# Reordering the start of a pipelined attention and expert kernel across its engines

## What was changed

- ScalarE's 12 shifts of the very first group come at the head of step 0 of body 0, ahead of stage A of block 1, instead of in steps 1 and 2.
- In body -1 the second and third pair of q and k products (`qk2`, `qk3`) move from steps 15 and 20 to steps 22 and 23.
- The input of block 1 is loaded ahead of the first expert chunks, and GpSimd takes its differences ahead of the expert weights.
- The pattern's limit (`softmax_limit`, split off `softmax_power`) comes behind the quotient, two steps later, as long as no expert tile runs; afterwards it stays in its step.
- GpSimd's scaling of V moves from ahead of the scaling in step 7 to step 8; VectorE's copy of V (`values`) moves from step 9 to step 12. `c_top` moves from the head of step 14 to step 13.

```diff
@@ misc_jobs
+                if k < 0:
+                    A = {at: A[at] for at in A if at < 15} | {22: ("qk2", a_qk_lin, 2), 23: ("qk3", a_qk_lin, 3)}
@@ sync
+            load_x(1)
             load_chunk(0)
             load_chunk(1)
...
-                    if t == 9 and runs(k + 2):
+                    if t == 9 and k >= 0 and runs(k + 2):
                         load_x(k + 2)
@@ scalar
+            def shift(b, g, first, n):
+
+                sc.wait_ge(*b_front.at(b, NF * g + B_NEG))
+                if first == 0:
+                    sc.wait_ge(*b_front.at(b, NF * (g - 2) + B_R))
+                shifted, scores = ai[(g + b) % 2], sint[(g + b) % 2]
+                for i in range(first, first + n):
+                    last = S.activation(shifted[:, i, :], scores[:, i, :], ACT.Relu, bias=nmax[:, i:i + 1])
+                if first + n == UNITS:
+                    last.then_inc(b_sub.sem, 1)
...
+                    if k == 0 and t == 0:
+                        shift(0, 0, 0, UNITS)
                     for name, b, _, _ in misc_jobs(k, t):
...
+                            if b + g > 0:
+                                shift(b, g, part * n, n)
@@ gpsimd
+            def v_pool(b):
+                ...
                 for t in range(STEPS):
-                    if t == 7 and runs(k):
-                        ...
                     if t % 8 == 7:
                         for b, g in front_at(k, t):
                             pool.wait_ge(*b_back.at(b, NB * g + B_RS4))
...
+                    if t == 8 and runs(k):
+                        v_pool(k)
-                    if t == 20 and runs(k + 2):
+                    if t == 20 and k >= 0 and runs(k + 2):
                         differences(k + 2)
...
                         if k == -1:
                             pool.wait_ge(*a_split.at(0, 1))
+                            differences(1)
                             expert_weights()
@@ vector
-                ve.wait_ge(*b_back.at(b, NB * g - 1))
+                ve.wait_ge(*b_back.at(b, NB * g - 2))
...
-                    if t == 14 and runs(k - 1):
-                        c_top(k - 1)
...
-                    if t == 9 and runs(k):
+                    if t == 12 and runs(k):
                         values(k, par)
+                    if t == 13 and runs(k - 1):
+                        c_top(k - 1)
                     for part, when, at in ((softmax_max, 0, front_at), (softmax_power, 2, back_at),
                                            (softmax_quotient, 4, front_at), (softmax_exp, 6, front_at)):
                         if t % 8 == when and t != 16:
                             for b, g in at(k, t):
                                 part(b, g)
+                    if t % 8 == (4 if ffn_at(k, t)[0] < 0 else 2):
+                        for b, g in back_at(k, t):
+                            softmax_limit(b, g)
```

More of the change, by code:

```diff
@@ L921, in projection_weights, with row @@
                 assert n_prep[0] == POOL_DONE, n_prep[0]
+            def v_pool(b):
+                def row(j):
+                    return vrow[:, j, :].unsqueeze(1).to_broadcast([128, 4, C])
+                pool.wait_ge(*a_v_act.at(b, 1))
+                G.tensor_tensor(vf[:], vf[:], row(0), ALU.mult).then_inc(a_v_lin.sem, 1)
+                pool.wait_ge(*a_v_lin.at(b, 0))
+                G.tensor_tensor(vf[:], vf[:], row(1), ALU.add).then_inc(a_v_lin.sem, 1)
+                pool.wait_ge(*a_v_lin.at(b, 1))
+                pool.wait_ge(*a_v_dve.at(b - 1))
+                G.tensor_scalar(v8[:], vf[:], 1.0, 1.0, ALU.mult, ALU.mult).then_inc(a_v_lin.sem, 1)
             def body(k, par):
                 for t in range(STEPS):
-                    if t == 7 and runs(k):
[L927 to L935, removed]
                     if t % 8 == 7:
@@ L1178, in softmax_power, with softmax_limit @@
                 last.then_inc(sem, 1)
+            def softmax_limit(b, g):
+                f = NB * g
+                sem = b_back.sem
                 ve.wait_ge(*b_back.at(b, f + B_T6))
```

## The program it belongs to

```python
h = tok(x, w)                       # pairs of tokens: sum(softmax(pair @ w) * pair), 375 -> 187 tokens
h = h + attn(layernorm(h), ...)     # 12 heads of 16, integer fake quantization
h = h + ffn(layernorm(h), ...)      # 16 experts, top 4, computed densely

# attention, per head
h = fq_act(x @ fq_weight(w_qkv).T + b_qkv, s_a1)
attn = log_int_softmax(fq_act(q @ k.T * Dh ** -0.5, s_attn))
o = fq_act(attn @ v, s_a2)
out = fq_act(o @ fq_weight(w_proj).T + b_proj, s_a3)

# log_int_softmax: x_int less its row maximum, clamped; q = floor(x_int / x0_int), r the rest;
# exp_int = floor((r * (r + b_int) + c_int) * 2 ** (30 - q)); the output is 2 ** -round_log2(sum / exp_int)

# ffn, every expert on every token
h = swiglu(t @ w1[e] + b1[e]); y = h @ w2[e] + b2[e]; out = sum_e weight[e] * y
```

## Baseline

| | |
|---|---|
| median of 3 runs | 554.05 us |
| profiled execution | 553.19 us, span of the slowest core 551.4 us |
| busy share of PE / DVE / ACT / POOL | 72 / 75 / 66 / 28% |
| 43 to 74 us: DVE / ACT busy, of 31.00 | 20.16 / 18.88 us, PE clock 0.61 |
| 74 to 98 us: DVE / ACT busy, of 24.00 | 21.38 / 18.13 us, PE clock 0.50 |
| 98 to 123 us: DVE / ACT busy, of 25.00 | 20.64 / 22.72 us, PE clock 0.50 |
| 123 to 149 us: DVE / ACT busy, of 26.00 | 24.31 / 23.31 us, PE clock 0.50 |
| 149 to 176 us: DVE / ACT busy, of 27.00 | 24.81 / 14.42 us, PE clock 0.50 |
| 200 to 250 us: PE / DVE / ACT busy, of 50.00 | 48.81 / 44.21 / 44.05 us, PE clock 0.98 |

### Profiler output for the unedited kernel

The page is one execution under the profiler, slowest core; times in us unless marked ns, Lnnn a source line. Parts: engine busy times, 40 slices in busy tenths (PEclk is TensorE's granted clock), DMA queues, the critical chain, the costliest instruction groups (busy, mean ns, idle before and its releaser), DMA issues.

```text
span 551.4 us, 7413 instructions; the slowest of 8 cores (545.7 to 551.4 us)
## 1 busy us (share of the span) xinstructions
PE 398.3 (72%) x2340; PEld 257.9 (47%) x2340; DVE 416.0 (75%) x657; ACT 361.2 (66%) x770; POOL 154.9 (28%) x175
## 2 busy tenths in 40 slices
PE   1456225156431879998869998985988996999996
PEld 0223112023211446665546665653656765667775
DVE  4712898979998798979977999799899845554442
ACT  1056587989773788886747979783685754545552
POOL 1072373544856040307051111335020403100000
PEclk9986655555555879999779999987999999799999
DMA  4606134052402054131200443312055260054310
GB/s 132 137 22 214 42 88 126 18 142 75 124 1 44 2 130 100 59 89 41 57 2 17 125 112 85 75 43 44 5 127 120 68 136 0 2 116 136 76 40 22
DMA packets 52722, 41.26 MB, mean 75 GB/s; under 512 B 33802, under 2 KB 50122, under 8 KB 52554
## 3 DMA queue, kind: packets, MB, share of 16 engines
q1 hardware_dynamic: 51628, 40.54, 29.9%
q10 hardware_dynamic: 1056, 0.26, 0.2%
HBM read 32.42 MB, written 1.28 MB: 61 GB/s over the span
## 4 chain that ended last, share of the span: by engine, by line
DVE 39%; PE 25%; ACT 16%; issue 9%; DMA 6%; POOL 4%; SPq 1%; ACTq 0%; DVEq 0%; POOLq 0%
PE bank L626 13%; PE bank L655 8%; DVE ee L1145 6%; DVE rsum L1153 5%; ACT ai L804 4%; DVE uring L1264 3%; DVE rmax L1119 3%; DVE q L1017 3%; ACT ee L818 2%; DVE pat L1173 2%; ACT sint L834 1%; DVE th L1017 1%; DVE pf L1017 1%; POOL crstd L962 1%; DMA res<-recip 1%
## 5 line engine op out<-in xcount | busy, mean ns | idle before, releaser
L655 PE MATMUL bank<-w,uring 128*128 128x192 f32 x576 | 113.7, 337 | 0.0
L626 PE MATMUL bank<-tT,w1h 128*128 128x384 f16 x384 | 99.0, 341 | 9.2 <-ACT uring L706 8.2
L655 PEld LDWEIGHTS bank<-w,uring 128*128 128x128 f32 x576 | 100.5, 197 | 7.0 <-issue 0.9
L626 PE MATMUL bank<-tT,w1l 128*128 128x384 f16 x384 | 97.5, 337 | 0.0
L941 POOL TENSOR_SCALAR ee<-ee,rs 128x187 f32<-128x187 f32 x96 | 49.8, 537 | 128.5 <-DVE rs L1157 128.5
L1268 DVE SCALAR_TENSOR_TENSOR uring<-lring,uring 128x384 f32<-128x384 f32 x96 | 55.1, 574 | 24.3 <-ACT lring L793 16.2
L706 ACT ACTIVATE uring<-bank 128x384 f32<-128x384 f32 x96 | 46.5, 484 | 38.8 <-PE bank L626 38.5
L626 PE MATMUL bank<-tT,w1hR 128*128 128x384 f16 x192 | 64.8, 338 | 0.0
L791 ACT ACTIVATE lring<-bank 128x384 f32<-128x384 f32 x96 | 46.9, 488 | 27.3 <-PE bank L626 21.4
L804 ACT ACTIVATE ai<-sint,nmax 128x187 f16<-128x187 int8 x144 | 51.5, 438 | 3.2 <-DVE nmax L1017 3.2
L793 ACT ACTIVATE lring<-lring 128x384 f32<-128x384 f32 x96 | 50.2, 523 | 3.0
(11 more groups left out here) (172 smaller groups left out, 726.6 us busy)
## 6 DMA issues: line engine op xcount, KB each, us to landing
lring<-w_rows SPq DMA_DIRECT2D x96, 96.0 KB, 3.0
wring<-w_rows SPq DMA_DIRECT2D x96, 96.0 KB, 2.9
lring<-in_w SPq DMA_DIRECT2D x4, 768.0 KB, 4.8
uring<-in_w SPq DMA_DIRECT2D x4, 768.0 KB, 5.0
w<-in_w SPq DMA_DIRECT2D x1, 2304.0 KB, 10.5
x<-in_x SPq DMA_DIRECT2D x8, 192.0 KB
ee<-in_wqk SPq DMA_DIRECT2D x1, 960.0 KB, 7.8
out<-res SPq DMA_DIRECT2D x8, 96.0 KB
```

Of the source, the lines that this page charges most:

```text
L626: last = mm(ps[:, 0:COLS], w[:, col:col + 128], T[:, j, :], start=n == 0, stop=n == 4)
L655: last = mm(o, slot_cols(u[t3 % RING][:, :], s), w2[:, t3, :], start=False, stop=t3 == TILES - 1, skip_group_check=True)
```

## A guess before measuring

The first 181 us were bound by a chain alternating between VectorE and ScalarE, with TensorE and VectorE nearly full behind 200 us. Terms -5.5 + 1 + 2 = -2.5, with V work about -3, gave 551.0 us, range 546.5 to 554.8.

## Measured

Slower: a run takes 1.3% more time than it did.

The changed kernel took 561.9 us (median of 4 runs, 560.93 to 562.57) against 554.37 us for the kernel before (4 runs): a ratio of 1.0129, with a 95% interval of 1.0099 to 1.0159. It is slower by about 7.5 us. A gain of 3 us was forecast. The slowest core of its profiled execution has a span of 560.8 us. All ratios here leave out the executions in which the cores of one die ran some per cent longer than the others.

A forecast was written before the change was run, and what follows sets the result against it.

The forecast's parts named there:

- The price at the first expert tile: Fifth group: late V product ahead of the first expert product moves it from 181.00 to 186; 2 us charged.
- The slack of 3 us: First expert tile: ScalarE not ready before 184, though the product began at 181.00, so only 2 us charged.
- the end of the chain: Fifth group: quotient about 4 us, limit 1.55, transpose 5 to 6, behind about 175, give 186.
- V's move: Prologue: some V work taken off the path, turning the sum from -2.5 to about -3 us.
- The price in the earlier groups: Groups before the fifth: pattern transposed about 4 us later, V product ahead of scores; slip of perhaps 1 us.
- The limit bought next to nothing: Ahead of each quotient: 1.55 us freed, counted as nothing because ScalarE, 22.72 of 25 us busy, sets the pace from 98 us.
- The gain of the first group: First softmax group: quotient near 50 instead of 57.01; exponential gains about 5.5 us, as ScalarE's stage A work remains.
- The other side: Late transposes hold TensorE at four groups and the first expert product, 2 us each: 556 us; slower 0.13.

## Review

### Why the prediction was wrong

**The main cause.** The change made the kernel 1.3% slower, 561.9 against 554.37 us, because the pattern's limit was put behind the quotient. The transpose waits for the limit, TensorE's product with V waits for the transpose, and TensorE takes that product ahead of the first expert product. With the limit alone put back the changed kernel took 555.17 us, a ratio of 1.0005 to the kernel before; the late limit alone, added to the kernel before, took 562.35 us, a ratio of 1.0109. The shifts at the head, the sooner input and the later q and k products together are no loss: the changed kernel with limit and V's work both put back took 553.31 us, a ratio of 0.9955.

**The sum, term by term.** The prediction took 5.5 us for the first group, about half a microsecond for V's work, and charged 1 us for the late limit in the earlier groups and 2 us at the first expert tile: a gain of 3. The ratios of four kernels, each with one part more, give the measured terms:

| what the kernel has of the change | ratio | this part, us | forecast, us |
|---|---|---|---|
| all but the late limit and V's new place | 0.9955 | -2.5 | -5.5 |
| and V's new place | 1.0005 | +2.8 | about -0.5 |
| and the late limit in the groups before the fifth | 1.0057 | +2.9 | +1 |
| and the late limit in the fifth, all of the change | 1.0129 | +4.0 | +2 |

Each ratio has an interval of about 0.3% either way, so no term is known to better than some 2 us; by the medians the second and third are 1.9 and 2.6 us. The terms depend on their order: with the limit late, V's place and the rest of the change made no difference (562.55 us with V put back).

**The price at the first expert tile was seen, and sized wrong.** The prediction worked out that the first expert product would slip from 181.00 to 186 on the slowest core, and charged only 2 us, since ScalarE would not be ready before 184 anyway. The slack of 3 us was right: the product can be read about 1.8 us behind its start (189.86 to 191.68 in the changed kernel), and in the kernel before, ScalarE ended the load of its activation table at 185.67 and started its first expert activation at 185.69, though the product stood at 181.00. In the changed kernel the product slipped by 8.9 us and the activation by 6.0, from 185.69 to 191.68, of which ScalarE waited 4.90. The step that failed is the end of the chain, 189.86 and not 186, so that 6 us were left on the slowest cores instead of 2:

- The quotient started at 177.77, not at 175 (176.79 before), which is 2.8 us, and took 5.1 us and not 4, since its last operation took 2.40 us there, as it had before the change, where the first group's takes 1.33. The V product itself, 0.7 us ahead of the expert product, was not counted. Limit and transpose were sized rightly or a little long: 1.54 and 4.8 us for 1.55 and 5 to 6.
- V moved on GpSimd kept that start from coming sooner. Limit and V's copy were off VectorE's way to the projection, 1.55 and 2.30 us, and yet the projection's first operation stood at 166.06 for 165.91, because two operations took 4.59 and 3.24 us beside GpSimd instead of 1.33 and 1.76. V's copy then stood right ahead of the quotient, for 0.93 us. The prediction had counted V's move as a small gain. It is a loss of its own: 555.17 us with it and 553.31 without, once the limit is back.
- Behind the activation the exponential waited on VectorE too: 194.28 for 188.28.

The limit put back in this one group gave 557.79 us, 4.1 us less. With the product with V moved behind the first expert tile's products instead, and the pattern as late as before, the first expert product stood at 181.79 and the kernel had a ratio of 1.008 for 1.0129.

**The price in the earlier groups was put at 1 us and was about 2.6.** That is the difference between 557.79 us (limit back in the last group only) and 555.17 us (back in all). TensorE's waits for the pattern there were 11.72, 6.75 and 5.75 us, where they had been 5.30, 2.08 and 0.40; with the limit put back alone they were 9.30, 3.01 and 0.35. In the fourth group the product with V stood ahead of the second half of the next block's V on TensorE, so ScalarE waited 5.04 us for it.

**The limit bought next to nothing.** It was counted as nothing, since ScalarE sets the pace from 98 us on. In the fourth group that holds: VectorE, relieved of the limit, waits 3.18 us for ScalarE's shifts before the quotient, and the stretch from the third maximum to the fourth is 0.6 us shorter than with the limit put back. But the reading rests on one window, 98 to 123 us. From 149 to 176 us VectorE was the fuller engine, busy 24.81 of 27 us against 14.42, and there the late limit did bring the projection nearer: 12.5 us behind the fifth maximum, where it stood 14.0 us behind it with the limit put back. That 1.4 us was lost again at the wait for the pattern.

**The gain of the first group was sized too large.** Forecast was 5.5 us for the exponential. It started at 60.27 instead of 63.80 on the slowest cores, 3.5 us, 1.4 of which the maximum itself had gained; in the mean of the cores it is 2.7 us. The quotient came 8.1 us sooner (48.90 for 57.01), so the shifts at the head did what they were to do, but stage A of the next block then set the pace: TensorE's f32 products for it ran from 50.05 to 56.06 in pairs of about 1.0 us, and VectorE waited 3.78 us for the tanh behind them. In the kernel before they took 0.59 us a pair on its slowest core, though 1.01 on six of the eight. No run tests that account. At the second group's maximum the mean gain of the cores is 4.7 us with the whole change, and 3.0 us with limit and V put back.

**The other side was named.** The strongest way to lose had been put as the late transposes holding TensorE at each group and at the first expert tile, with 556 us as the price and a chance of 0.13 of being slower. The mechanism is the measured one; its time was 6 us too low and its chance far too small.

The rule of the in-order engine is also in the Trainium skill (PSUM — Partial Sum Buffer, "Engine vs sequencer instructions"): matmuls start and complete in program order. The traces agree: 8.81 us of TensorE idle with an expert product ready behind the one that waited, and with that product moved behind, the expert tile started at 181.79.

For VectorE beside GpSimd the Trainium skill (SBUF — State Buffer, "Who interferes with whom") says that a VectorE instruction in a two-port mode contends with GpSimd for a shared pair of ports, where the one that issues first holds the pair for its whole length and the other fully blocks. It also says that a VectorE instruction with two SBUF inputs contends with a GpSimd instruction that reads SBUF. The lengths here go that way, 4.59 for 1.33 us and 3.24 for 1.76 us; no run here shows the ports themselves.

### What to carry to other kernels

Before a short operation is moved later because it seems to wait for nothing, follow its result to every in-order queue that waits for it, through the DMA too, and ask what stands behind that wait in the queue: here 1.55 us of VectorE work feeds a transpose of nearly 5 us that stands ahead of the whole expert phase. Work out the end of that chain link by link, each at the length that it has in that very group, and start it no sooner than the trace of before does unless something on its way gets shorter; here the slack of 3 us was right and the chain was 3.9 us too short. When several parts move at once, price each as if it were alone: here a gain, a small loss and a large loss were put in together, and the gain alone made the kernel 0.45% faster. The prices need not add up, so a part that seems harmless beside a larger loss (V's place here) has to be measured without it.

### What the runs showed of the hardware

- From issue to landing the transpose of the 128x2304 pattern took 4.7 us in the median, before and after the change, and 6.0 us at most (5.4 after); from the end of the limit to TensorE's product it was 4.8 us in the changed kernel's fifth group (184.29 to 189.13).
- The mean granted clock did not order the cores' spans. With the limit put back alone, cores with a mean granted clock of 0.972 and 0.976 had spans of 550.0 and 546.9 us, and cores with 0.838 and 0.841 had 549.4 and 546.7.
- The same product took two lengths at the same granted clock. At 1.00, the higher of the two levels (2.4 GHz), a pair of f32 products took 1.01 us in the changed kernel (L550, 50 to 56 us; the starts of the pairs 0.94 us apart) and 0.59 us in the kernel before (L547, at 51.66 to 52.70; starts 0.52 us apart), where it had also taken 1.01 us at 14 us with 1.00. TensorE had been idle 1.85 us before the slow stretch. Before the fast one it had been fully busy from 48 to 51 us, with a granted clock of 0.50. What makes the difference stays open.
